# A four-layer gated transformer block on one core: all engines' orders replaced at once

## What was changed

The four lists in `ORDER` are replaced; the loads and their order stay. Three waits are added that the new orders need. The number of `Z.w` steps falls from 17 (`Z.w0` to `Z.w16`) to 6 (`Z.w0` to `Z.w5`); all other steps are there as before, in another order. Of the 130 lines of the diff, the heads of the lists and the waits:

```diff
     "tensor": """
-        Z.w0 A.kv0 Z.w1 Z.w2 Z.w3 A.T0 A.kv1 A.q0 A.T1 Z.w4 C.r0 A.q1 A.kT0 Z.w5 Z.w6 Z.w7 A.qT0 Z.w8 Z.w9 Z.w10
-        Z.w11 A.s0 Z.w12 Z.w13 Z.w14 A.s1 A.kT1 A.qT1 A.T2 A.mT0 A.kv2 A.q2 A.s2 D.st0 Z.w15 A.s3 D.st1 Z.w16 A.T3
-        A.mT1 A.kT2 D.pv0 A.qT2 D.st2 A.kv3 A.s4 D.st3 D.oT0 A.q3 A.s5 D.pv1 D.aT0 A.T4 D.oT1 A.mT2 A.q4 A.kv4 D.o0
...
+        Z.w0 A.T0 A.kv0 A.T1 A.q0 A.kv1 Z.w1 Z.w2 Z.w3 C.r0 A.q1 A.qT0 A.kT0 Z.w4 Z.w5 A.s0 A.kT1 A.s1 A.qT1 A.T2
+        A.mT0 A.s2 D.st0 A.kv2 A.s3 D.st1 A.q2 A.mT1 D.pv0 D.st2 A.kv3 D.oT0 A.T3 A.qT2 A.kT2 D.aT0 A.q3 A.s4 D.st3
+        D.o0 A.s5 D.pv1 A.kT3 A.T4 A.mT2 D.oT1 D.st4 D.aT1 A.kv4 D.o1 D.st5 A.q4 A.qT3 D.pv2 A.s6 F.T0 D.oT2 A.s7
...
     "vector": """
-        C.w0 A.ln0 A.ln1 C.b0 C.n0 A.xn0 A.xn1 A.ln2 C.m0 A.xn2 A.kn0 C.v0 C.s0 A.ln3 A.ln4 A.qn0 C.o0 A.KT0 A.kn1
-        C.g0 W.l0 C.kl0 A.qn1 A.m0 W.l1 A.m1 A.KT1 W.l2 W.l3 A.xn3 A.ln5 A.m2 A.kn2 A.qn2 A.m3 A.xn4 A.ln6 A.KT2
-        A.xn5 A.ln7 A.m4 D.rn0 A.m5 A.kn3 A.xn6 D.rn1 A.qn3 D.x0 F.st0 A.KT3 A.qn4 A.kn4 D.x1 F.st1 F.ln0 F.xn0 A.m6
...
+        C.w0 A.ln0 A.ln1 A.xn0 C.b0 A.xn1 C.n0 C.m0 A.qn0 A.kn0 C.v0 C.s0 A.kn1 A.ln2 C.o0 A.xn2 A.KT0 A.qn1 A.m0
+        A.KT1 A.m1 C.g0 C.kl0 A.m2 A.ln3 A.m3 A.kn2 A.ln4 A.qn2 A.xn3 A.ln5 D.rn0 A.KT2 A.xn4 A.kn3 A.m4 A.qn3 A.m5
+        D.x0 D.rn1 W.l0 A.KT3 F.st0 A.ln6 D.x1 F.st1 F.ln0 A.kn4 A.xn5 F.xn0 A.qn4 A.m6 D.rn2 A.m7 A.KT4 D.x2 F.lo0
+        A.m8 A.ln7 A.m9 F.st2 W.l1 F.g0 W.l2 D.rn3 F.g1 A.kn5 F.g2 A.qn5 W.l3 D.x3 F.st3 F.g3 F.ln1 A.xn6 A.KT5 W.l4
...
     "scalar": """
-        C.kh0 C.g0 A.v0 A.aT0 A.ch2 A.ch3 W.h0 A.sq0 A.kh0 A.aT1 A.v1 A.qh0 A.sq1 W.h1 W.h2 A.kh1 A.QT0 W.h3 A.qh1
-        W.h4 W.h5 W.h6 W.h7 A.mT0 A.aT2 A.QT1 A.ch4 A.v2 A.sq2 D.e0 A.kh2 A.qh2 D.e1 A.mT1 A.aT3 W.h8 A.QT2 D.e2
...
+        A.aT0 A.v0 A.sq0 C.kh0 A.v1 A.ch2 A.qh0 A.aT1 A.kh0 C.g0 A.kh1 W.h0 A.sq1 A.QT0 A.qh1 A.QT1 A.mT0 A.ch3 D.e0
+        A.aT2 A.v2 D.e1 A.sq2 A.mT1 A.kh2 A.ch4 D.po0 A.qh2 D.e2 A.v3 A.aT3 A.QT2 D.ev0 A.sq3 A.kh3 D.e3 W.h1 D.po1
...
     "gpsimd": """
-        C.f0 C.r0 C.s0 A.ln0 A.ln1 A.kr0 A.ln2 A.cl2 A.cl3 A.qr0 A.kl0 A.kr1 A.ql0 A.qr1 C.p0 A.kl1 A.ql1 W.l0 W.l1
-        A.ln3 A.cl4 A.kr2 A.qr2 A.ln4 A.kl2 A.ql2 A.ln5 A.ln6 W.l2 W.l3 A.ln7 W.l4 A.kr3 A.qr3 A.kl3 A.ql3 A.kr4
...
+        C.f0 C.r0 A.ln0 A.ln1 C.s0 A.kr0 A.qr0 A.kr1 A.ql0 A.kl0 A.ln2 A.qr1 A.kl1 A.cl2 A.ql1 C.p0 A.cl3 W.l0 A.ln3
+        A.kr2 W.r0 A.qr2 A.kl2 A.ql2 A.kr3 A.ln4 A.qr3 A.kl3 A.cl4 A.ql3 W.l1 A.kr4 A.ln5 F.ln0 A.qr4 A.kl4 A.ql4
...
             def c_out(_):
                 dve.wait_ge(S["vbo_ps"], 2)
+                dve.wait_ge(S["gates_ready"], 1)
...
             def d_x1(n):
                 dve.wait_ge(S["o_ps"], n + 1)
+                if n == 0:
+                    dve.wait_ge(S["gates_ready"], 1)
...
                 pe.wait_ge(S["a_aT"], n + 1)
                 if n == 0:
                     pe.wait_ge(S["wq_in"], 16)
+                    pe.wait_ge(S["ones_ready"], 7)
+                    pe.wait_ge(S["brow_ready"], 3)
```

More of the change, by code:

```diff
@@ L17 @@
     "tensor": """
-        Z.w0 A.kv0 Z.w1 Z.w2 Z.w3 A.T0 A.kv1 A.q0 A.T1 Z.w4 C.r0 A.q1 A.kT0 Z.w5 Z.w6 Z.w7 A.qT0 Z.w8 Z.w9 Z.w10
-        Z.w11 A.s0 Z.w12 Z.w13 Z.w14 A.s1 A.kT1 A.qT1 A.T2 A.mT0 A.kv2 A.q2 A.s2 D.st0 Z.w15 A.s3 D.st1 Z.w16 A.T3
-        A.mT1 A.kT2 D.pv0 A.qT2 D.st2 A.kv3 A.s4 D.st3 D.oT0 A.q3 A.s5 D.pv1 D.aT0 A.T4 D.oT1 A.mT2 A.q4 A.kv4 D.o0
-        D.aT1 A.kT3 D.st4 D.o1 A.qT3 D.st5 A.qT4 D.pv2 A.s6 F.T0 D.oT2 A.s7 D.aT2 A.kT4 D.o2 A.mT3 A.s8 D.st6 F.u0
-        A.s9 D.st7 F.u1 A.mT4 A.T5 D.pv3 A.kv5 D.oT3 A.q5 D.aT3 F.u2 D.o3 F.u3 D.st8 A.qT5 A.kT5 F.u4 A.s10 D.st9
@@ new lines @@
+        A.mT0 A.s2 D.st0 A.kv2 A.s3 D.st1 A.q2 A.mT1 D.pv0 D.st2 A.kv3 D.oT0 A.T3 A.qT2 A.kT2 D.aT0 A.q3 A.s4 D.st3
+        D.o0 A.s5 D.pv1 A.kT3 A.T4 A.mT2 D.oT1 D.st4 D.aT1 A.kv4 D.o1 D.st5 A.q4 A.qT3 D.pv2 A.s6 F.T0 D.oT2 A.s7
+        A.kT4 D.aT2 A.qT4 D.o2 A.mT3 A.s8 D.st6 F.u0 A.s9 D.st7 F.u1 A.T5 D.pv3 A.mT4 A.q5 D.oT3 A.kv5 F.u2 D.aT3
+        F.u3 D.o3 F.d0 F.u4 F.d1 A.kT5 A.qT5 F.u5 A.s10 D.st8 F.u6 A.s11 D.st9 F.T1 F.d2 A.T6 D.pv4 A.mT5 F.u7 A.kv6
+        A.q6 D.oT4 F.u8 F.d3 F.u9 D.aT4 F.d4 D.o4 A.qT6 A.kT6 F.d5 D.st10 A.s12 F.d6 F.d7 D.st11 A.s13 F.u10 F.u11
@@ new lines @@
+        D.pv5 A.mT6 A.T7 F.d8 A.kv7 L.T0 D.oT5 A.q7 F.u12 D.aT5 F.u13 L.sc0 D.o5 F.u14 F.d9 F.d10 A.kT7 D.st12 A.qT7
+        L.pT0 F.u15 D.st13 A.s14 L.ro0 F.d11 D.pv6 A.s15 F.T2 F.d12 D.oT6 F.d13 F.d14 F.d15 D.aT6 F.u16 A.mT7 D.o6
+        F.u17 D.st14 F.u18 D.st15 F.u19 D.pv7 F.d16 L.T1 D.oT7 F.u20 D.aT7 L.sc1 D.o7 F.u21 L.pT1 F.d17 R.T0 F.u22
+        F.d18 L.ro1 F.d19 F.u23 F.T3 R.lg0 F.d20 F.d21 F.u24 F.d22 R.pT0 F.u25 F.d23 F.u26 B.u0 B.u1 R.T1 F.u27 B.u2
+        F.u28 F.u29 B.d0 B.d1 L.T2 B.d2 B.u3 B.d3 F.d24 L.sc2 R.lg1 F.u30 L.pT2 F.d25 F.d26 F.u31 B.d4 L.ro2 R.pT1
@@ L33 @@
+        F.d27 B.d5 F.d28 F.d29 F.d30 B.u4 F.d31 B.d6 B.d7 B.u5 R.T2 B.u6 B.d8 R.lg2 L.T3 B.d9 B.d10 L.sc3 R.pT2 B.d11
+        B.u7 L.pT3 B.d12 L.ro3 B.u8 B.u9 B.u10 B.d13 B.d14 B.d15 R.T3 B.u11 B.d16 B.d17 R.lg3 B.d18 B.d19 B.d20 B.d21
+        R.pT3 B.d22 B.u12 B.d23 B.u13 B.u14 B.d24 B.d25 B.u15 B.d26 B.d27 B.d28 B.d29 B.d30 B.d31
     """,
     "vector": """
-        C.w0 A.ln0 A.ln1 C.b0 C.n0 A.xn0 A.xn1 A.ln2 C.m0 A.xn2 A.kn0 C.v0 C.s0 A.ln3 A.ln4 A.qn0 C.o0 A.KT0 A.kn1
-        C.g0 W.l0 C.kl0 A.qn1 A.m0 W.l1 A.m1 A.KT1 W.l2 W.l3 A.xn3 A.ln5 A.m2 A.kn2 A.qn2 A.m3 A.xn4 A.ln6 A.KT2
@@ new lines @@
+        D.x0 D.rn1 W.l0 A.KT3 F.st0 A.ln6 D.x1 F.st1 F.ln0 A.kn4 A.xn5 F.xn0 A.qn4 A.m6 D.rn2 A.m7 A.KT4 D.x2 F.lo0
+        A.m8 A.ln7 A.m9 F.st2 W.l1 F.g0 W.l2 D.rn3 F.g1 A.kn5 F.g2 A.qn5 W.l3 D.x3 F.st3 F.g3 F.ln1 A.xn6 A.KT5 W.l4
+        F.g4 A.m10 F.xn1 A.m11 F.g5 F.g6 W.l5 F.g7 F.lo1 A.kn6 A.qn6 D.rn4 F.g8 F.g9 D.x4 A.KT6 A.m12 F.x0 L.ln0
+        A.xn7 A.m13 L.xn0 F.g10 F.g11 D.rn5 A.kn7 F.g12 L.m0 D.x5 A.qn7 F.st4 F.g13 L.c0 F.st5 F.g14 F.ln2 A.KT7 W.l6
+        A.m14 F.xn2 L.x0 F.g15 F.lo2 D.rn6 A.m15 R.ln0 F.x1 D.x6 F.g16 L.ln1 F.g17 F.st6 L.xn1 F.g18 D.rn7 F.g19
@@ L46 @@
+        F.g20 L.m1 D.x7 W.l7 R.xn0 F.st7 L.c1 F.ln3 F.g21 F.xn3 L.x1 R.T0 F.g22 F.g23 F.lo3 R.t0 R.ln1 F.g24 R.pT0
+        F.g25 F.x2 R.xn1 F.g26 L.ln2 W.l8 F.g27 F.g28 L.xn2 R.T1 L.m2 F.g29 R.t1 L.c2 F.g30 W.l9 F.g31 R.pT1 L.x2
+        R.ln2 R.xn2 F.x3 L.ln3 B.x0 B.x1 L.xn3 R.T2 R.t2 L.m3 R.pT2 L.c3 L.x3 R.ln3 R.xn3 B.x2 B.x3 R.T3 R.t3 R.pT3
+        B.x4 B.x5 B.x6 B.x7
     """,
     "scalar": """
-        C.kh0 C.g0 A.v0 A.aT0 A.ch2 A.ch3 W.h0 A.sq0 A.kh0 A.aT1 A.v1 A.qh0 A.sq1 W.h1 W.h2 A.kh1 A.QT0 W.h3 A.qh1
@@ L59 @@
-        R.T3 B.g8 B.g9 B.g10 B.g11 B.g12 B.g13 B.g14 B.g15
+        A.aT0 A.v0 A.sq0 C.kh0 A.v1 A.ch2 A.qh0 A.aT1 A.kh0 C.g0 A.kh1 W.h0 A.sq1 A.QT0 A.qh1 A.QT1 A.mT0 A.ch3 D.e0
+        A.aT2 A.v2 D.e1 A.sq2 A.mT1 A.kh2 A.ch4 D.po0 A.qh2 D.e2 A.v3 A.aT3 A.QT2 D.ev0 A.sq3 A.kh3 D.e3 W.h1 D.po1
+        W.h2 A.mT2 W.h3 A.qh3 A.aT4 D.ev1 D.e4 A.v4 D.e5 A.sq4 A.QT3 A.kh4 D.po2 A.qh4 F.hi0 W.h4 W.h5 D.ev2 A.QT4
+        A.mT3 W.h6 A.ch5 D.e6 W.h7 D.e7 W.h8 F.t0 A.aT5 D.po3 A.mT4 F.t1 F.h0 A.ch6 A.v5 A.sq5 F.t2 F.h1 D.ev3 A.kh5
@@ new lines @@
+        W.h9 A.qh5 F.t3 F.t4 A.QT5 W.h10 F.t5 D.e8 F.h2 D.e9 F.h3 W.h11 F.t6 A.ch7 F.hi1 A.mT5 F.h4 A.aT6 F.t7 D.po4
+        A.v6 A.sq6 F.h5 W.h12 A.kh6 W.h13 A.qh6 F.h6 F.t8 D.ev4 F.t9 F.h7 A.QT6 D.e10 D.e11 F.t10 F.h8 D.po5 A.mT6
+        A.aT7 F.t11 F.h9 A.v7 F.h10 L.T0 F.h11 D.ev5 F.t12 A.kh7 F.t13 A.sq7 A.qh7 L.e0 F.t14 F.h12 F.h13 D.e12 F.h14
+        A.QT7 L.pT0 D.e13 F.t15 D.po6 F.hi2 F.h15 D.ev6 W.h14 W.h15 A.mT7 F.t16 F.t17 D.e14 F.h16 D.e15 F.h17 F.t18
+        D.po7 F.t19 F.h18 L.T1 W.h16 F.t20 D.ev7 L.e1 F.h19 F.t21 R.T0 L.pT1 F.h20 F.t22 F.h21 W.h17 F.t23 F.hi3
@@ L60 @@
+        F.h22 W.h18 F.h23 F.t24 F.t25 F.h24 F.t26 B.g0 B.g1 R.T1 F.t27 F.h25 F.t28 F.t29 F.h26 L.T2 B.g2 L.e2 L.pT2
+        F.h27 F.h28 F.t30 W.h19 F.h29 F.t31 F.h30 F.h31 B.g3 B.g4 R.T2 B.g5 B.g6 L.T3 L.e3 L.pT3 B.g7 B.g8 B.g9 B.g10
+        R.T3 B.g11 B.g12 B.g13 B.g14 B.g15
     """,
     "gpsimd": """
-        C.f0 C.r0 C.s0 A.ln0 A.ln1 A.kr0 A.ln2 A.cl2 A.cl3 A.qr0 A.kl0 A.kr1 A.ql0 A.qr1 C.p0 A.kl1 A.ql1 W.l0 W.l1
-        A.ln3 A.cl4 A.kr2 A.qr2 A.ln4 A.kl2 A.ql2 A.ln5 A.ln6 W.l2 W.l3 A.ln7 W.l4 A.kr3 A.qr3 A.kl3 A.ql3 A.kr4
@@ new lines @@
+        A.kr2 W.r0 A.qr2 A.kl2 A.ql2 A.kr3 A.ln4 A.qr3 A.kl3 A.cl4 A.ql3 W.l1 A.kr4 A.ln5 F.ln0 A.qr4 A.kl4 A.ql4
+        A.ln6 A.cl5 W.l2 W.l3 A.ln7 W.l4 F.l0 A.kr5 A.qr5 F.l1 A.cl6 A.kl5 A.ql5 F.ln1 W.l5 F.l2 F.l3 F.l4 A.kr6
+        A.qr6 F.l5 A.cl7 A.kl6 A.ql6 F.l6 F.l7 L.ln0 F.l8 F.l9 A.kr7 A.kl7 A.qr7 F.l10 A.ql7 F.l11 W.l6 F.ln2 F.l12
+        F.l13 F.l14 F.l15 F.l16 L.ln1 F.l17 F.l18 W.l7 R.ln0 F.ln3 F.l19 F.l20 F.l21 W.l8 F.l22 F.l23 R.ln1 B.l0
+        F.l24 L.ln2 B.l1 W.l9 F.l25 F.l26 B.l2 F.l27 F.l28 F.l29 F.l30 F.l31 R.ln2 B.l3 B.l4 L.ln3 B.l5 B.l6 R.ln3
@@ L69 @@
+        B.l7 B.l8 B.l9 B.l10 B.l11 B.l12 B.l13 B.l14 B.l15
     """,
```

## The program it belongs to

```python
x = x + tanh(g_xattn[0]) * L0_xattn(layernorm(x), ctx, ...)   # 16 heads of 16; q and k with RMS norm; one image context; out projection
x = x + tanh(g_ffn[0])   * L0_ffn(layernorm(x), w_gate_up, w_down)   # silu(gate) * up, 1024 wide
x = x + tanh(g_xattn[1]) * L1_xattn(layernorm(x), ctx, mask)  # one head, softmax(x ctx^T / 16) ctx, masked keys
x = x + tanh(g_ffn[1])   * L1_ffn(layernorm(x), Wr, br, W1, W2)  # router picks 4 of 16 blocks; gelu(x W1^T) * mask, then W2
```

## Where the time went without the edit

| | us |
|---|---|
| median of 3 runs (lowest to highest) | 241.23 (240.63 to 241.75) |
| the profiled execution's own time | 240.37 |
| its span in the trace | 238.5 |
| busy: PE, DVE, ACT, POOL | 224.6, 152.3, 128.0, 112.7 |
| mean granted TensorE clock, as a share of full speed | 0.993 |

### Profiler output for the unedited kernel

How to read it: one execution, slowest core, us unless ns; L and a number is a source line. 1 busy time by engine, 2 the same in 40 slices (tenths; PEclk the granted TensorE clock), 3 DMA queues, 4 the chain that set the end, 5 groups by cost and what they waited for, 6 DMA issues and landing times.

```text
span 238.5 us, 5887 instructions
## 1 busy us (share of the span) xinstructions
PE 224.6 (94%) x2310; PEld 202.8 (85%) x2310; DVE 152.3 (64%) x398; ACT 128.0 (54%) x274; POOL 112.7 (47%) x153
## 2 busy tenths in 40 slices
PE   8699587998899999999999999999999999999994
PEld 8468465786689898998898999999999999999994
DVE  3898989557966884299599557798543475732011
ACT  2358484768766678774762554333456739242530
POOL 7369958565417247662813231624325323532441
PEclk9999997999999999999999999999999999999999
DMA  5999700000000000000000000000000010000011
GB/s 168 386 407 378 296 4 4 4 0 3 0 3 0 3 1 4 0 3 3 0 3 0 3 0 5 0 0 3 0 3 0 0 47 1 0 19 28 3 44 44
DMA packets 6032, 11.15 MB, mean 47 GB/s; under 512 B 883, under 2 KB 3956, under 8 KB 6006
## 3 DMA queue, kind: packets, MB, share of 16 engines
q1 hardware_dynamic: 5568, 9.99, 11.3%
q10 hardware_dynamic: 438, 0.79, 1.2%
HBM read 9.73 MB, written 1.05 MB: 45 GB/s over the span
## 4 chain that ended last, share of the span: by engine, by line
PE 71%; DVE 10%; POOL 5%; issue 4%; DMA 4%; SPq 2%; ACT 2%; DVEq 0%; POOLq 0%; ACTq 0%
PE W L832 34%; PE GG L832 17%; PE DM L832 13%; DMA wgu_raw<-in_wgu 4%; DVE mx L651 2%; PE W L915 1%; PE DM L848 1%; POOL rms L308 1%; PE W L975 1%; POOL q L305 1%; DVE nm L659 1%; POOL k L305 1%; PE W L981 1%; PE W L848 1%; PE W L908 1%
## 5 line engine op out<-in xcount | busy, mean ns | idle before, releaser
L305 POOL TENSOR_TENSOR h_lo<-hf,h_hi 128x256 fp32r<-128x256 f32 x32 | 23.5, 744 | 47.0 <-ACT h_hi L411 47.0
L832 PE MATMUL GG<-fT_hi,wgu_hi 128*128 128x256 f32 x128 | 37.8, 296 | 0.3 <-DVE hf L714 0.3
L832 PE MATMUL GG<-fT_lo,wgu_hi 128*128 128x256 f32 x128 | 36.0, 281 | 0.0
L832 PE MATMUL GG<-fT_hi,wgu_lo 128*128 128x256 f32 x128 | 35.9, 280 | 0.0
L305 POOL TENSOR_TENSOR hb_lo<-hb,hb_hi 128x512 fp32r<-128x512 f32 x16 | 20.6, 1292 | 28.5 <-ACT hb L535 28.3
L832 PEld LDWEIGHTS GG<-fT_hi,wgu_hi 128*128 128x128 f32 x128 | 24.1, 188 | 1.4 <-DVE hf L714 0.5
L832 PEld LDWEIGHTS GG<-fT_lo,wgu_hi 128*128 128x128 f32 x128 | 24.1, 189 | 0.0
L832 PEld LDWEIGHTS GG<-fT_hi,wgu_lo 128*128 128x128 f32 x128 | 24.1, 189 | 0.0
L502 ACT ACTIVATE hf<-GG 128x256 f32<-128x256 f32 x32 | 12.2, 385 | 20.7 <-PE GG L832 20.5
L712 DVE SCALAR_TENSOR_TENSOR hf<-hf,GG 128x256 f32<-128x256 f32 x32 | 13.3, 416 | 14.4 <-ACT hf L502 14.4
L832 PE MATMUL W<-bT_hi,w_hi 128*128 128x256 f32 x64 | 20.1, 315 | 0.0
(11 more groups left out here) (253 smaller groups left out, 674.5 us busy)
## 6 DMA issues: line engine op xcount, KB each, us to landing
wgu_raw<-in_wgu SPq DMA_DIRECT2D x4, 512.0 KB, 11.9
w_raw<-in_w SPq DMA_DIRECT2D x4, 512.0 KB, 9.3
wd_raw<-in_wd SPq DMA_DIRECT2D x2, 512.0 KB, 12.9
cs<-in_ctx SPq DMA_DIRECT2D x1, 1024.0 KB, 16.6
out_x<-xs SPq DMA_DIRECT2D x8, 128.0 KB, 1.8
xs<-in_x SPq DMA_DIRECT2D x1, 768.0 KB, 7.9
csT<-in_ctxT SPq DMA_DIRECT2D x1, 768.0 KB, 8.7
wkv_raw<-in_wkv ACTq DMA_DIRECT2D x1, 512.0 KB, 6.7
```

Source lines behind the costliest of these rows:

```text
L305: POOL.tensor_tensor(out, full, hi, ALU.subtract).then_inc(S[s], 1)
L832: return nc.tensor.matmul(out, a, b, start=start, stop=stop, skip_group_check=True)
```

## Forecast, written ahead of the run

TensorE was taken as full after 80 us, with that stretch's start set before 64 us, where VectorE and GpSimd are busiest. 241.2 - 4.5 (earlier FFN) + 1.5 (clock dip 1, splits or order 0.5) = 238.2 us, range 234.0 to 241.8 us.

## Measured

Change in run time: -6.1%.

| | us |
|---|---|
| before, median of 4 runs (lowest to highest) | 240.93 (240.22 to 241.75) |
| after, median of 4 runs (lowest to highest) | 226.14 (226.03 to 226.44) |
| ratio, with its 95% interval | 0.9387 (0.9354 to 0.9420) |
| the profiled execution's own time, and its span | 226.03, 224.1 |
| busy: PE, DVE, ACT, POOL | 215.0, 146.0, 124.5, 111.9 |

The kernel became 14.8 us faster, nearly five times the 3.0 us that was forecast from 241.2 us, and the time lies under the range.

A forecast was written before the change was run, and what follows sets the result against it.

The forecast's parts named there:

- the start before 64 us decides: Start of TensorE's full stretch: said to be what can move, and to be set before 64 us.
- the full stretch behind it: After 80 us TensorE is full; work there neither removed nor added, so nothing was expected of it.
- late splits or a poorer order: In the full stretch: a wait for splits or a poorer order may give 0.5 us back.
- the FFN starts about 4.5 us earlier: Before the FFN: fewer dummies and later VectorE and GpSimd splits together start it about 4.5 us earlier.
- 1.8 us from dummies: TensorE before the first scores: 88 dummy matmuls go, 4.9 us, of which about 1.8 us in the chain count.
- 1.8 us from VectorE's splits: VectorE before the third score maximum: three of four weight splits move behind the FFN's first normalization, saving 1.8 us.
- 1 us from GpSimd's: GpSimd early on: its weight splits go later too, for perhaps 1 us.
- a VectorE split costs its own 0.60 us: VectorE's early weight splits: one stood in the chain with 0.60 us, so three were priced at 1.8 us.
- a longer dip of the clock: TensorE's clock: fewer dummies leave it idler and it is granted less afterwards, costing 1 us.
- a clock at half from 20 to 60 us: Rival, TensorE's in-order queue: 5 us more, late splits 1.5 us, giving 243 us; slower by over 0.5% had chance 0.14.

## Looking back

### Why it came out so, and what of the prediction held

**Main cause.** The change brings the input of the first FFN 11.6 us earlier (its low part starts at 51.71 us instead of 63.30 us), and behind it the new order has a fixed length, 169.0 us. That is 11.6 of the 14.35 us by which the last product comes earlier; the other 2.76 us are won behind the input. The fixed length is shown by the experiments on the new order: whatever they undid ahead of the input, the way from there to the last product stayed the same. It belongs to the order behind the input, though: with the old order behind the new start it is 176.34 us, and only 4.9 us of the gain in time are left. So the early start is worth its 11.6 us together with the new order of the rest, which takes up the weight splits that the start puts off.

| kernel | FFN's input, us | last product, us | between |
|---|---|---|---|
| before | 63.30 | 235.05 | 171.75 |
| before, most dummies out | 66.18 | 237.87 | 171.69 |
| before, GpSimd's first splits late | 62.30 | 234.04 | 171.74 |
| after | 51.71 | 220.70 | 168.99 |
| after, dummies back | 54.43 | 223.42 | 168.99 |
| after, opening as before | 55.41 | 224.41 | 169.00 |
| after, splits early again | 60.80 | 229.78 | 168.98 |
| after, tile 2's projections first | 62.01 | 231.01 | 169.00 |
| new order up to the first gate-and-up product, old order behind | 53.84 | 230.18 | 176.34 |

**What makes the start short.** No single part was found that does it alone; it is one order of the first tiles' steps, in which each of several parts costs when it is undone. Undone alone in the new kernel, the early opening (normalize tile 0 before the bias rows are prepared) gave back 4.3 us of time, the later weight splits (of ScalarE, VectorE and GpSimd together) 9.3 us, tile 1's scores ahead of tile 2's projections 9.3 us (part of it a new wait of that edit), and the missing dummies 2.7 us. The sum, 25.6 us, is more than the whole gain of 14.8 us, so they overlap and their shares cannot be told apart by these runs. The other way round, two parts brought alone into the old kernel gained nothing clear: with GpSimd's early splits moved back it took 240.64 us against 240.32 us, and with most dummies out 244.45 us. Part of what each undoing cost is the clock: with the splits early again it fell to 0.66 from 20 to 30 us and to 0.83 from 40 to 50 us, and with tile 2's projections first to 0.83 and 0.76 from 20 to 40 us. In the kernel with the opening put back, one of four runs had a mean clock of 0.998 and took 228.93 us, 2.8 us over the kernel after, so by that one run some 1.5 of its 4.3 us are the clock's, an estimate. The price of one dip could also be read between two traces, 1.5 us: the kernel with the new order up to the first gate-and-up product had its clock at 0.83 from 20 to 30 us, and with the same steps as the kernel after it came to tile 1's row maximum at 30.09 us instead of 28.55 us.

Point by point:

- *That the start before 64 us decides, and the full stretch behind it stays as it is.* The first half was right. The stretch behind it, on which the prediction expected to lose up to 0.5 us to late splits or a poorer order, became 2.76 us shorter. From the first gate-and-up product on, the weight loads of TensorE take as long in both (160.3 us before, 160.5 us after), so what went is not work but time between the loads (11.1 us from the FFN's input to the last product before, 8.1 us after). Before, the chain of waits leaves TensorE for other engines in four stretches (76.7 to 79.9, 109.4 to 118.5, 155.6 to 165.3 and 188.4 to 191.1 us); after, from 52 us to the last product it does not leave it once. TensorE shows as idle for only 0.88 us of the way before and 0.23 us after, so most of the 2.76 us does not show as idle time of TensorE, and how much each stretch held was not tried.
- *That the FFN starts about 4.5 us earlier, 1.8 us from dummies, 1.8 us from VectorE's splits, 1 us from GpSimd's.* This is the step that failed: it started 11.6 us earlier. The prediction took single rows out of one chain and added their lengths. It left the order of the attention's steps unpriced. On TensorE the first scores of tile 0 come 3.7 us earlier: the first transpose no longer waits for the bias rows and the first key and value product (with this opening put back alone in the new kernel the scores came 2.6 us later, at 21.91 us against 19.31 us, and with the dummies put back alone 1.5 us later, at 20.79 us). Tile 0's row maximum is transposed 5.6 us earlier and tile 1's 9.0 us earlier, so another 3.4 us are gained between them, where the kernel before had tile 2's projections and norms in front of tile 1's second maximum. With these put back alone, tile 1's came at 36.32 us instead of 28.55 us, part of it by a new wait on GpSimd.
- *That a VectorE split costs its own 0.60 us.* Too little where it could be seen; VectorE's splits were not moved alone. A split costs what waits behind it: with the new order up to the first gate-and-up product and the old behind it, three VectorE splits and the steps behind them stood ahead of a row maximum, and TensorE waited 3.13 us for it. With the splits of all three engines back early, VectorE stood idle for 3.12 us on a root that GpSimd had behind three splits.
- *That VectorE's instructions have the price of their rows whatever GpSimd does.* It was not said, but the sum took it so. Before, the two negations of tile 0's row maximum (128x16 numbers) took 1.06 and 1.19 us beside GpSimd's splits; after, the eight pairs of the kernel take 0.22 and 0.17 us on average, against 0.46 and 0.48 us. With GpSimd's first splits moved back in the old kernel, tile 0's transposed maximum came 1.8 us earlier, but tile 1's only 0.8 us, since its negations then took 1.17 and 1.19 us, and the time did not clearly change (240.64 us against 240.32 us).
- *That fewer dummies mean a longer dip of the clock, 1 us.* The sign was wrong here: the clock was 1.00 throughout, against 0.92 and 0.91 from 30 to 50 us before, and the 32 products of probabilities and values of tile 0 took 1.08 us instead of 1.68 us. The mechanism is real: with the dummies out of the old order the clock was 0.81 to 0.85 from 20 to 50 us and the kernel 1.5% slower. But the new order fills TensorE with real work (10.00 us of the ten from 30 us on, 7.96 us before) and did without; with the dummies put back the clock was 1.00 as well, and the time 228.87 us. This fits the rule of the Trainium skill, "TensorE: Matmul & The Clock Gate" (What's actually happening), by which the array's clock is throttled by default and activity releases it. It is no guarantee: one execution with the same lists up to the first gate-and-up product had a clock of 0.83 from 20 to 30 us.
- *That the way to a slower kernel is a clock at half from 20 to 60 us.* It did not come; the run with the dummies out of the old order shows that it was a sensible rival.

### What to carry to other kernels

In a kernel whose late part keeps one engine full, find the step that starts the full part and judge a change of order by when that step comes; here it set the end to within 0.1 us in every variant that kept the new order behind it. An early start must be fitted into what follows: with the old order behind it, 4.9 of 14.8 us were left. Do not price a reordering by the lengths of the rows that leave the chain: a step in an in-order list costs what waits behind it, and here the parts of one order neither added up nor worked alone. Dummy work that keeps a clock up is worth its time only while the engine would idle otherwise; after a better order, try without it.

### What the runs showed of the hardware

- A small VectorE operation on SBUF can last as long as GpSimd's operation beside it. The negation of the row maximum, 128x16 numbers, takes 0.17 us alone; with a GpSimd subtraction of 128x512 running it took 1.06, 1.19 and 1.18 us in three rows of the kernel before and 1.17 and 1.19 us in two of the kernel with GpSimd's splits late, and ended 0.03 to 0.04 us behind it each time (27.57 us against 27.54 us, 28.80 us against 28.76 us, 37.25 us against 37.22 us, 35.43 us against 35.40 us and 36.66 us against 36.63 us). The row maximum that VectorE takes from PSUM was not lengthened: before, it took 1.23 us at 25.25 us, inside a GpSimd subtraction that ran from 24.64 to 26.32 us, and 1.23 us at 43.89 us with no GpSimd operation beside it. The Trainium skill, "SBUF — State Buffer" (Who interferes with whom), says that of the two engines the one that comes second is blocked for the whole instruction of the first, in some forms of VectorE's operations; the traces agree.
- The same list of steps can get either level of the clock. The kernel that has the new order only up to the first gate-and-up product runs the same lists as the kernel after until about 50 us. Its TensorE had 0.83 from 20 to 30 us in the profiled execution, and the kernel after 1.00; the mean clocks were 0.984 to 0.993 in all its four executions and 0.998 to 1.0 in the four of the kernel after. Why the two differ was not found. The timeline of TensorE in the two shows the price, first in that kernel, then in the kernel after (the row maximum of tile 0, a product of tile 2's projection, the row maximum of tile 1):

```profile
23.31 0.23 PE L941 MATMUL W<-ident,nm 128*128 128x128 f16 x1
...
25.90 0.63 PE L834 MATMUL W<-wkv_lo,c_hi 128*128 128x512 f32 x1
...
30.09 0.23 PE L941 MATMUL GG<-ident,nm 128*128 128x128 f16 x1
```

```profile
23.29 0.23 PE L941 MATMUL W<-ident,nm 128*128 128x128 f16 x1
...
25.03 0.39 PE L834 MATMUL W<-wkv_lo,c_hi 128*128 128x512 f32 x1
...
28.55 0.23 PE L941 MATMUL GG<-ident,nm 128*128 128x128 f16 x1
```

The two are 0.02 us apart before the dip; the same product takes 0.63 us instead of 0.39 us in it, and behind it tile 1's maximum is 1.54 us late.
